# Steps 2 to 8 of a feed-forward part: the UP projection by Strassen's product of halves

## The edit

Step 1 keeps the plain product, with its chunks taken in the order 0, 2, 1, 3 of each four. In steps 2 to 8, two chunks make a pair, and the pair's 256 features × 512 tokens with an inner dimension of 512 are cut into halves in all three directions. Seven products of halves (each 6 matmuls of 256 columns: three passes, two inner chunks) replace eight (which were 24 matmuls of 512 columns in a pair). The sums of weight halves (S1 to S4) are made once, in step 1, by GpSimd, and split by ScalarE and VectorE into the room of the cross-attention's weights; `w1` is loaded again for that in four transfers of 1 MB. The differences of input halves (T1 to T4) are made by GpSimd in each step, and the seven input operands split. The products go to PSUM; ScalarE copies the first to SBUF, and five additions of VectorE (`gather`) put the pair's hidden values together in SBUF, from where the gelu reads them. The turns of the next step's inputs move from the step's end to its pairs 4 and 5 and use two of the four banks that the products use; `down` of the last two chunks of a step comes behind the first pair of the next. The buffer of DOWN's input has four slots in place of two. The scale of UP leaves a factor of 4 of headroom for the sums.

```diff
+SPARE = 4.0
...
+            xf = sb("m_xf", [P, KC, TF], F32, st)
+            t_f = sb("m_t_f", [P, 4, 2, H2], F32, st)
+            xo_odd = sb("m_xo_odd", [P, 2, 7, 2, H2], F16, st)
...
+            xo_even = sb("m_xo_even", [P, 2, 7, 2, H2], F16, st)
+            bank_c, bank_d = [ps(f"m_ps_h{i}", [P, TF], F32, st) for i in range(2)]
+            ps_h = (bank_c, bank_d)
+            bank_a, bank_b = [ps(f"m_ps_x{i}", [P, TF], F32, st) for i in range(2)]
+            ps_x = (bank_a, bank_b)
...
+            B11, B21, T2, T1, T3, B22, T4 = range(7)
+            X_HALF = {B11: (0, 0), B21: (1, 0), B22: (1, 1)}
+            T_OF = {T1: 0, T2: 1, T3: 2, T4: 3}
+            S1, S2, S3, S4 = range(4)
...
+                first()
+                with engine.Fori(0, NM // 2 - 1) as i:
+                    for k in (1, 2):
+                        steady(Looped(i, 2, k), True)
+                steady(NM - 1, False)
...
+            S_HERE = {3: (0, 1), 4: (2,), 5: (3,), 7: (4,), 8: (5, 6), 9: (7,), 11: (8, 9), 12: (10, 11),
+                      14: (12, 13), 15: (14, 15)}
+            S_MADE_HERE = {1: 0, 6: 1, 10: 2, 13: 3}
+            XO_HERE = {13: range(0, 4), 14: range(4, 7)}
+            FLIP_HERE = {7: 0, 8: 1, 9: 2, 10: 3}
...
+                    def load_w1(u):
+                        if u > 0:
+                            sp.wait_ge(m["s_made"], 4 * u)
+                        sp.dma_start(w_raw[:], units[UP][u].rearrange("(c p) f -> p c f", p=P)
+                                     ).then_inc(m["m_raw_in"], 16)
...
+                    def product(g, bank, half, lhs, op, done=None):
+                        n = 0
+                        for hw, hx in PASSES:
+                            for c in range(2):
+                                last = nc.tensor.matmul(bank[:, half * H2:half * H2 + H2], lhs(hw, c),
+                                                        xo(g)[:, hx, op, c], start=(n == 0), stop=(n == 5))
+                                n += 1
+                        if done is not None:
+                            last.then_inc(m[done], 1)
+                    def up_pair(g, p, nxt):
+                        q = pair_no(g, p)
+                        u, i = divmod(p, 2)
+                        def plain(k2, f2):
+                            cols = slice((i + 2 * f2) * P, (i + 2 * f2 + 1) * P)
+                            return lambda hw, c: w1[hw][:, u, 2 * k2 + c, cols]
+                        def summed(op):
+                            return lambda hw, c: w_s[hw][:, u, op, c * H2 + i * P:c * H2 + i * P + P]
+                        pe.wait_ge(m["p1_free"], at(q + 1))
+                        if p == 0:
+                            pe.wait_ge(m["xo_lo_done"], at(g * 7))
+                        if nxt and p in (5, 6):
+                            pe.wait_ge(m["xf_done"], at(g * MB + 2 * (p - 5) + 1))
+                        product(g, bank_a, 0, plain(0, 0), B11, "p1_done")
+                        pe.wait_ge(m["b_free"], at(q + 1))
+                        if nxt and p in (5, 6):
+                            pe.wait_ge(m["xf_done"], at(g * MB + 2 * (p - 5) + 2))
+                        product(g, bank_b, 0, plain(1, 0), B21)
+                        if p == 0:
+                            pe.wait_ge(m["s_lo_done"], 16)
+                        product(g, bank_b, 1, summed(S2), T2, "p26_done")
+                        if p == 0:
+                            pe.wait_ge(m["gelu_done"], at(g * FC))
+                        pe.wait_ge(m["c_free"], at(q + 1))
+                        product(g, bank_c, 0, summed(S1), T1)
+                        product(g, bank_c, 1, summed(S3), T3, "p57_done")
+                        pe.wait_ge(m["d_free"], at(q + 1))
+                        product(g, bank_d, 0, summed(S4), B22)
+                        product(g, bank_d, 1, plain(1, 1), T4, "p34_done")
...
                     def flip(g, b):
                         pe.wait_ge(m["m_xn_done"], at((g - 1) * MB + b + 1))
-                        if b >= 2 or known(g, 2):
-                            pe.wait_ge(m["m_xTl_done"], at((g - 1) * MB + b - 1))
                         for kc in range(KC):
-                            last = nc.tensor.transpose(ps_x[b % 2][:, kc], xn[:, b, kc * P:(kc + 1) * P], ident[:])
+                            last = nc.tensor.transpose(ps_x[b % 2][:, kc * P:(kc + 1) * P],
+                                                       xn[:, b, kc * P:(kc + 1) * P], ident[:])
                         last.then_inc(m["m_xT_done"], 1)
...
+                    def first():
+                        for k in range(FC):
+                            up(k)
+                            if k >= FIRST_LAG:
+                                down(0, k - FIRST_LAG)
+                            if k in FLIP_HERE:
+                                b = FLIP_HERE[k]
+                                if b >= 2:
+                                    pe.wait_ge(m["xf_done"], b - 1)
+                                flip(1, b)
+                    def steady(g, nxt):
+                        for p in range(NP):
+                            up_pair(g, p, nxt)
+                            if p == 0:
+                                down(g - 1, FC - 2)
+                                down(g - 1, FC - 1)
+                                continue
+                            down(g, 2 * p - 2)
+                            if nxt and p in (4, 5):
+                                pe.wait_ge(m["p1_free"], at(pair_no(g, p) + 2))
+                                flip(g + 1, 2 * (p - 4))
+                                pe.wait_ge(m["b_free"], at(pair_no(g, p) + 2))
+                                flip(g + 1, 2 * (p - 4) + 1)
+                            down(g, 2 * p - 1)
+                        if not nxt:
+                            down(g, FC - 2)
+                            down(g, FC - 1)
+                    run(pe, first, steady)
...
+                    def copy_flip(g, b):
                         act.wait_ge(m["m_xT_done"], at((g - 1) * MB + b + 1))
-                        act.wait_ge(m["h_done"], at(g * FC))
-                        nc.scalar.copy(xT[:, HI, :, b * P:(b + 1) * P], ps_x[b % 2][:]).then_inc(m["m_xTh_done"], 1)
-                    def high(g, j):
-                        act.wait_ge(m["gelu_done"], at(g * FC + j + 1))
-                        if j >= 2:
-                            act.wait_ge(m["down_done"], at(g * (FC + MB - 1) + j - 1))
-                        elif known(g, 1):
-                            act.wait_ge(m["down_done"], at(g * (FC + MB - 1) - (MB if j == 0 else 0)))
-                        nc.scalar.activation(g_r[:, j % 2, HI], g_t[:, j % 2], ACT.Copy, scale=up_by[:, SG:SG + 1]
-                                             ).then_inc(m["gh_done"], 1)
-                    def steps(g, prev, nxt):
-                        for j in range(FC):
-                            gelu(g, j)
-                            high(g, j)
-                            if not prev:
-                                for k in split_here(j):
-                                    unit_st, u, c = MLP_PIECES[k]
-                                    no = SPLIT_MLP + k
-                                    act.wait_ge(stage_in[no % 2], 16 * (no // 2 + 1))
-                                    nc.scalar.activation(w16[HOME[unit_st]][:, u, HI, c], w_stage[:, no % 2], ACT.Copy,
-                                                         scale=weight_scale(unit_st, u, up_by)).then_inc(w_hi_done, 1)
-                        if nxt:
-                            for b in range(MB):
-                                flip(g + 1, b)
-                    run(act, steps)
+                        if known(g, 2):
+                            act.wait_ge(m["xo_lo_done"], at((g - 1) * 7))
+                        nc.scalar.copy(xf[:, :, b * P:(b + 1) * P], ps_x[b % 2][:].rearrange("p (c t) -> p c t", c=KC)
+                                       ).then_inc(m["xf_done"], 1)
+                    def x_high(g, op):
+                        if op in T_OF:
+                            act.wait_ge(m["t_made"], at((g - 1) * 4 + T_OF[op] + 1))
+                            src = t_f[:, T_OF[op]]
+                        else:
+                            act.wait_ge(m["xf_done"], at(g * MB))
+                            src = x_part(op)
+                        nc.scalar.copy(xo(g)[:, HI, op], src).then_inc(m["xo_hi_done"], 1)
...
+                            for n in S_HERE.get(k, ()):
+                                s_high(n)
+                            if k in FLIP_HERE:
+                                copy_flip(1, FLIP_HERE[k])
+                            for op in XO_HERE.get(k, ()):
+                                x_high(1, op)
...
+                    def steady(g, nxt):
+                        for p in range(NP):
+                            act.wait_ge(m["p1_done"], at(pair_no(g, p) + 1))
```

(174 more changed lines are left out.)

216 lines of the change are left out of this document (112 added, 104 removed).

## The program it belongs to

```python
ln_out = layernorm(x, ln3_s, ln3_b)
mlp_out = gelu(ln_out @ w1 + b1) @ w2 + b2      # w1: 512 x 2048 (UP), w2: 2048 x 512 (DOWN)
return x + mlp_out
```

## Where the time went without the edit

| what | value |
|---|---|
| median of 3 runs | 1738.61 us (1737.92 to 1739.41) |
| the profiled execution, its time and its span | 1738.24 us, 1736.4 us |
| TensorE matmul busy over the span | 1677.1 us (97%) |
| VectorE, ScalarE, GpSimd busy over the span | 1037.4, 1036.8, 657.9 us |
| stretch 1060 to 1150 us (first MLP step): TensorE, VectorE, ScalarE, GpSimd busy | 88.57, 45.80, 41.33, 10.49 of 90 us |
| stretch 1240 to 1330 us (middle of the MLP): the same | 89.44, 28.75, 27.53, 10.30 of 90 us |
| granted TensorE clock from 1060 us on | 1.00 |

### Profiler output for the unedited kernel

One profiled execution on the slowest core, in us unless ns is written; L12 is line 12 of the kernel. 1 busy time (PEld: TensorE's weight loads), 2 busy tenths in 40 slices (PEclk: granted clock), 3 DMA queues, 4 the chain that ended last, 5 costly groups with the idle time before them and its releaser, 6 DMA issues. The chain is left out here.

```text
span 1736.4 us, 40380 instructions
## 1 busy us (share of the span) xinstructions
PE 1677.1 (97%) x13342; PEld 1036.5 (60%) x13342; DVE 1037.4 (60%) x3584; ACT 1036.8 (60%) x3138; POOL 657.9 (38%) x812
## 2 busy tenths in 40 slices
PE   3799999999999999999999989999999999999999
PEld 2567677776766767777677754444444444444444
DVE  6778888777776688888788764432424242424221
ACT  2578777788887878788788874432323233323332
POOL 0355656565564655656556560101010101111010
PEclk9899999999999999999999999999999999999999
DMA  5232322222231333333333213120202020202010
GB/s 161 84 116 89 103 88 82 90 92 92 90 98 59 90 110 100 108 100 117 106 96 111 83 44 128 55 73 1 72 0 72 0 72 0 72 0 72 0 49 25
DMA packets 83237, 130.31 MB, mean 75 GB/s; under 512 B 14144, under 2 KB 22336, under 8 KB 83136
## 3 DMA queue, kind: packets, MB, share of 16 engines
q1 hardware_dynamic: 83136, 129.04, 23.1%
HBM read 103.83 MB, written 25.17 MB: 74 GB/s over the span
## 5 line engine op out<-in xcount | busy, mean ns | idle before, releaser
L1264 POOL TENSOR_TENSOR a_p_s<-a_p_s,a_rcp 128x512 f32<-128x512 f32 x256 | 266.3, 1040 | 403.4 <-DVE a_rcp L896 403.0
L765 ACT ACTIVATE a_p_s<-a_t_s,a_mx 128x128 f32<-128x128 f32 x1024 | 398.8, 397 | 9.1 <-DVE a_mx L887 9.1
L1448 PE MATMUL m_ps_y<-w,m_g_r 128*128 128x512 f16 x1536 | 353.2, 379 | 0.8 <-DVE m_g_r L1533 0.8
L1434 PE MATMUL m_ps_h<-mlp_xT,w 128*128 128x512 f16 x1536 | 349.8, 379 | 1.7 <-PEq L412 1.7
L1533 DVE SCALAR_TENSOR_TENSOR m_g_r<-m_g_t,up_by,m_g_r 128x512 f16<-128x512 f32 x128 | 103.2, 806 | 407.1 <-ACT m_g_r L1506 406.8
L887 DVE CUSTOM_DVE_ANT_0 a_t_s<-a_ps_s,a_m_add 128x128 f32<-128x128 f32 x1024 | 237.2, 287 | 48.1 <-DVE a_ps_s L877 47.7
L1434 PEld LDWEIGHTS m_ps_h<-mlp_xT,w 128*128 128x128 f16 x1536 | 150.2, 98 | 181.7 <-issue 2.2
L1448 PEld LDWEIGHTS m_ps_y<-w,m_g_r 128*128 128x128 f16 x1536 | 150.2, 98 | 177.6 <-DVE m_g_r L1533 1.3
L1489 ACT ACTIVATE m_g_t<-m_ps_h,bias_cols,back 128x512 f32<-128x512 f32 x128 | 99.4, 777 | 222.7 <-PE m_ps_h L1434 222.7
L1506 ACT ACTIVATE m_g_r<-m_g_t,up_by 128x512 f16<-128x512 f32 x128 | 92.4, 722 | 187.7 <-PE m_ps_y L1448 185.8
L765 ACT ACTIVATION_READ_ACCUMULATOR a_p_s<-a_t_s,a_mx 128x1 f32 x1024 | 198.2, 194 | 0.0
(11 more groups left out here) (118 smaller groups left out, 2264.6 us busy)
## 6 DMA issues: line engine op xcount, KB each, us to landing
w_stage<-in_w SPq DMA_DIRECT2D x64, 256.0 KB, 3.3
a_x_t<-in_x SPq DMA_DIRECT2D x32, 256.0 KB, 2.6
a_res_t<-in_x SPq DMA_DIRECT2D x32, 256.0 KB, 3.2
x_after_self<-a_y_t SPq DMA_DIRECT2D x32, 256.0 KB, 2.1
w_stage<-in_ctx SPq DMA_DIRECT2D x32, 256.0 KB, 3.0
a_x_t<-x_after_self SPq DMA_DIRECT2D x32, 256.0 KB, 2.7
a_enc_t<-in_ctx SPq DMA_DIRECT2D x32, 256.0 KB, 3.4
a_res_t<-x_after_self SPq DMA_DIRECT2D x32, 256.0 KB, 2.9
```

The costliest lines, as they stand in the source:

```text
L765: last = nc.scalar.activation(p_s[:, n % 2, j], t_s[:, n % 2, j], ACT.Exp, scale=-1.0, bias=mx[:, n % 2, j:j + 1], accum_out=sums[:, n % 2 ...
L1264: nc.gpsimd.tensor_tensor(p_s[:, n % 2], p_s[:, n % 2], rcp[:, n % 2].unsqueeze(2).to_broadcast([P, HQ, P]), ALU.mult).then_inc(s["normal" ...
L1434: last = nc.tensor.matmul(ps_h[j % 2][:], w1[hw][:, j // KC, kc, (j % KC) * P:(j % KC + 1) * P], xT[:, hx, kc], start=(k == 0), stop=(k == ...
L1448: last = nc.tensor.matmul(ps_y[b][:], g_r[:, j % 2, hg, b * P:(b + 1) * P], w2[hw][:, j // KC, j % KC], start=(j == 0 and x == 0), stop=(j ...
```

## Measured

The kernel now needs 1.4% less time.

The kernel takes 1713.49 us after the change (median of 4 runs, 1711.82 to 1714.33) against 1738.26 us before (4 runs, 1737.78 to 1739.41): a ratio of 0.9857, 95% interval 0.9845 to 0.9868, 24.8 us less. The profiled execution took 1713.72 us, its span is 1712.1 us.

The account below looks back on a forecast made before the run. TensorE was taken to set the time in the MLP, busy 89.44 of 90 us. The terms summed as 1738.6 - 33 - 4 + 5 = 1706 us, with a range of 1698 to 1720 us.

Parts of the forecast that it names:

- Seven products save 33 us: MLP pairs: 42 matmuls of 256 columns take 4.59 us against 5.18 us, saving 0.59 us a pair, 33 us over 56 pairs.
- The turns of the next inputs, moved amid the step, give 4 us more: Old step ends: TensorE idled 4.0 us in all behind VectorE; amid the step the turns should not wait, 4 us gained.
- The extra handovers between the engines cost 2 to 3 us: At the extra handovers a loss of 2 to 3 us was expected.
- The loss at the end of step 1, 1 to 4 us: End of step 1: 1 to 4 us lost, as the last sums of weights are split only behind its last gelu.
- the added work to be off the path: Per pair of some 9.8 us, VectorE's gather takes 3.4 us and rounding about 1.6 us, so added work does not bound.
- A wait for a PSUM bank in every pair: Rival: TensorE waits for banks behind queued copy and gather, 1 us a pair, about 1758 us; slower by over 0.2%: 0.05.

## Afterwards

### Why the prediction was right about the gain and wrong about step 1

- **Seven products save 33 us: right, and the main cause of the outcome.** A pair's 42 matmuls of 256 columns were put at 4.59 us from the pace of such matmuls in the attention, and took 4.58 us; a pair went from 10.36 to 9.76 us, 56 times. With one product of each pair made twice, so that eight stand there again, the kernel took 1750.03 us, 36.5 us more than with seven, and 11.8 us slower than before the change.
- **The turns of the next inputs, moved amid the step, give 4 us more: right.** Ahead of its turns TensorE had waited 4.0 us in all, 3.4 us of it in steps 2 to 8; after the change it waits for nothing there. These steps became 35.9 us shorter, and 37.7 us without the 1.8 us that their first pair inherits from step 1; the forecast was 33 + 4. No run moved the turns alone: this share is read from the traces.
- **The extra handovers between the engines cost 2 to 3 us: wrong, they cost nothing.** No wait of TensorE is listed behind the first pair of step 2.
- **The loss at the end of step 1, 1 to 4 us: the step that failed.** Step 1 lost 12.4 us: waits of TensorE up to 2.68 us all through it, and 1.8 us in the pair behind the last, most of it at half clock. The forecast held the added work to be off the path, and summed it for a pair of the later steps alone, with five additions of at most 0.69 us, which held; for step 1, where the sums of weights are made and split, it made no such sum. Two things were left out.
  - Operations of VectorE with two SBUF inputs took 1.7 us in place of 0.7 us while GpSimd made its sums. With the weights for the sums loaded in quarters, the kernel took 1705.65 us with the sums on VectorE and 1712.86 us with them on GpSimd; 5.2 us of these 7.2 us lie between the start of step 1 and the end of the next pair.
  - The 1 MB transfers stood ahead of the weight pieces in the same queue, so that ScalarE waited 6.17 us for a piece with a gelu behind it (3.53 us before the change). With the first two of them issued later the early waits of TensorE went, others came, and the kernel took 1712.31 us.

  Neither cause alone gave the time back. With the sums on VectorE but the transfers as they were, the waits at the step's start were 3.0 and 4.3 us and the kernel took 1714.10 us, no gain at all; with both edits it took 1710.96 us. With the sums on VectorE, the weights in quarters, and the residual's sums of GpSimd moved to the step's start it took 1705.65 us, 7.8 us less than the change as it was. Some 6 us of loss in step 1 remained even then: ScalarE still stood 5.4 us for a piece and VectorE 2.0 us for the third part of the weights, and what of the rest is the sheer work of the step stays open.
- **The reason given for that loss was also off.** It was to come from the last sums of weights, split only behind the last gelu; at the boundary TensorE waited 2.68 us for the LO halves (the remainders of the float16 split) of the turned inputs, which were late as VectorE had been slowed for 18 us before; behind them a weight load waited 0.6 us for the last sums.
- **A wait for a PSUM bank in every pair (put at 1758 us; 56 us on top of the forecast of 1706 us would be 1762 us): did not happen.** The first product's copy and the gather were in time in all 56 pairs.

So 1738.3 - 37.7 + 12.4 + 1 (the rest, ahead of the MLP and behind it) = 1714 us: the gain as forecast, the loss in the one step that prepares it three times the most that was allowed. That the total came within 8 us of the forecast of 1706 us owes some 2 to 3 us to luck: what was set aside for handovers was not needed.

The trace of before had shown the slowed operations. Three rows of VectorE's timeline in its step 1, at the time when GpSimd added the residual's bias (1094.56 to 1100.85 us):

```profile
1094.69 1.69 DVE L1560 SCALAR_TENSOR_TENSOR m_xn<-m_xn,m_rstd,norm_row 128x512 f32<-128x512 f32 x1 [0.51 <-POOL m_rstd L1605]
1096.30 3.43 DVE L1586 SCALAR_TENSOR_TENSOR w<-w_stage,up_by,w 128x512 f16<-128x512 f32 x2
1099.65 1.75 DVE L1533 SCALAR_TENSOR_TENSOR m_g_r<-m_g_t,up_by,m_g_r 128x512 f16<-128x512 f32 x1
```

The same operations took 0.75 us at all other times of that step. With VectorE busy 45.80 of 90 us, these 6 us cost TensorE one wait of 0.81 us, at 1101.46 us. With 23 LO halves to make in step 1 (16 of sums, 7 of inputs) in place of 4, and GpSimd's sums and differences beside it for some 30 us, the slowed operations cost much more.

### What to carry to other kernels

Where one engine sets the time with no gaps, its own instructions are the forecast: here 42 x 109 ns against 24 x 216 ns held to 0.01 us a pair. But the stage that prepares such a saving has other limits and needs a sum of its own, with each operation at the duration that it has beside the neighbours it will get, not alone. Work given to an idle engine is not free if it slows a busy one, as GpSimd's sums did here (5.2 us), and a long transfer is not free if short ones that are waited for come behind it in the queue.

### What the runs showed of the hardware

VectorE and GpSimd slowed each other. With both reading two inputs from SBUF and neither pausing, an operation on 128 x 512 elements took about 1.7 us on VectorE against 0.68 to 0.75 us alone, and 1.7 us on GpSimd against 1.27 us; an operation that VectorE began after a pause was slowed less (0.88 us at 1213.27 us). Two rows from after the change, of GpSimd and of VectorE, show one that is spared:

```profile
1100.51 1.71 POOL L1850 TENSOR_TENSOR m_s_f<-m_w_raw,m_s_f 128x512 f32<-128x512 f32 x1
```

```profile
1101.01 0.68 DVE L1744 BATCH_NORM_STATS2 m_stat<-m_x_t 128x6 f32<-128x512 f32 x1
```

The statistics, with one input, took their usual 0.68 us in the middle of a GpSimd sum. The gather's additions, with one input in PSUM, are spared too: the one of line 1727 took 0.69 us at 1210.86 us, while GpSimd made the residual's sums (1209.89 to 1215.28 us), and the one of line 1720 between 690 and 693 ns in all 56 pairs.

A wait of TensorE can cost more than its length. Behind the 2.68 us at the boundary the granted clock was at the lower level (0.50 from 1145 to 1148 us), and the 42 matmuls that followed took 1.8 us more. Its length alone does not tell: behind a wait of 2.05 us at the start of step 1 twelve matmuls kept their pace (a row of 2.76 us), behind one of 2.09 us in the kernel with the sums on VectorE and the transfers later they fell to a clock of 0.50 (a row of 4.45 us).
